# Row maxima of causal attention: one wide batch in four row tiles of TensorE in place of one chunk for each row block

### What is the reference?

```python
def _causal_attention(Q, K, V):
    scores = jnp.einsum('bhqd,bhkd->bhqk', Q, K) / jnp.sqrt(D)
    scores = jnp.where(causal, scores, -jnp.inf)
    probs = jax.nn.softmax(scores, axis=-1)
    return jnp.einsum('bhqk,bhkd->bhqd', probs, V)
...
xn = _layernorm(x)
x = x + _L0_attn_ref(xn, ...) + _L0_ffn_ref(xn, ...)
```

### What does the change do?

- The search multiplies only the high parts of q and k (32 rows) and not all 96. Four copies of the head's k lie in partitions 0-31, 32-63, 64-95 and 96-127 (`k_rep`), and beside each copy a quarter of the queries (`q_rep`: tile x has the row blocks x, x+4, x+8, ...). A batch of kind "rows" is four matmuls, one in each row tile of 32 rows, each 128 queries x 512 keys into a bank of its own, and one reduction over 128 x 4 x 512. There are 28 of these for each head, 2 of kind "rest" and 4 of kind "diag" (the masked blocks, computed as before over 96 rows), in place of 136 chunks.
- The four banks of the search are one set (the first head, with nothing beside it, alternates between two sets); the scores have two banks in place of three.
- The search for a head starts in slot 67 two heads ahead and ends in slot 64 of the head before; a batch comes behind the slot's product.
- `k_rep` and `q_rep` lie in buffers that only the last head's projection uses, two of each, and are loaded in tile 2 of the head two before.

```diff
@@ -627,38 +627,38 @@
 
 
 
-CHUNK_BLOCKS = QT // P
-
-
-def max_chunks():
-    chunks = []
-    for r in range(NB):
-        paired = r // 2 * 2
-        for j in range(0, paired, CHUNK_BLOCKS):
-            chunks.append(([r], j, min(CHUNK_BLOCKS, paired - j), True))
-        if r % (2 * TB) == 2 * TB - 2:
-            chunks.append((list(range(r - 2 * TB + 2, r + 1, 2)), None, 1, False))
-        if r % TB == TB - 1:
-            chunks.append(([r - 2, r], None, 2, False))
-    return chunks
+GROUPS = NB // TB
+HALF_GROUPS = GROUPS // 2
+
+
+def search_batches():
+    early, late = range(HALF_GROUPS), range(HALF_GROUPS, GROUPS)
+    rows = lambda groups: [("rows", g, j) for g in groups for j in range(g)]
+    return rows(early) + [("rest", 0, None)] + rows(late) + [("rest", 1, None)] \
+        + [("diag", g, None) for g in range(NB // (2 * TB))]
 
 
 PAIRS = score_pairs()
-CHUNKS = max_chunks()
+BATCHES = search_batches()
 NPAIR = len(PAIRS)
 NIT = 2 * NPAIR
 in_halves = lambda n: n % 3 != 0
 splits_before = lambda n: sum(1 for m in range(n) if in_halves(m))
 NSPLIT = splits_before(NIT)
-NCHUNK = len(CHUNKS)
+NBATCH = len(BATCHES)
 
 EARLY_Q = T - QT
 EARLY_K = T // 2
-LATE_CHUNK = min(c for c in range(NCHUNK) if CHUNKS[c][0][-1] * P >= EARLY_K)
-BANKS = 3
-MAXIMA = NB // CHUNK_BLOCKS + 1
-FIRST_SLOT = 3
-LAST_SLOT = NPAIR - 6
+LATE_BATCH = BATCHES.index(("rows", HALF_GROUPS, 0))
+DIAG_BATCH = BATCHES.index(("diag", 0, None))
+BANKS = 2
+TILES = P // D
+REST = GROUPS - 1
+DIAG = GROUPS
+MAXIMA = GROUPS + 1
+COPIES = (1 + TILES) * 16
+BEGIN_SLOT = NPAIR - 5
+END_SLOT = NPAIR - 7
 PV_LAG = 3
 OUT_LAG = 1
 NP_BUF = 6
...
@@ -675,25 +675,29 @@
     return sum(st[3] for st in PAIRS[n % NPAIR][1])
 
 
-def chunk_slots():
-
-    blocks_of = lambda chunk: len(chunk[0]) * chunk[2]
-    span = [width_of(n) if FIRST_SLOT <= n < LAST_SLOT else 0 for n in range(NPAIR)]
-    total, done, slot, slots = sum(blocks_of(c) for c in CHUNKS), 0, FIRST_SLOT, []
-    for chunk in CHUNKS:
-        while (done + blocks_of(chunk) / 2) * sum(span) >= total * sum(span[:slot + 1]) and slot < LAST_SLOT - 1:
-            slot += 1
-        slots.append(slot)
-        done += blocks_of(chunk)
+def batch_slots():
+
+    order = list(range(BEGIN_SLOT, NPAIR)) + list(range(END_SLOT))
+    span = [width_of(n) for n in order]
+    at, slots = 0, []
+    for c in range(NBATCH):
+        while (c + 0.5) * sum(span) >= NBATCH * sum(span[:at + 1]) and at < len(order) - 1:
+            at += 1
+        slots.append(order[at])
     return slots
 
 
-CHUNK_SLOT = chunk_slots()
-
-
-def chunks_at(slot):
-
-    return [c for c in range(NCHUNK) if CHUNK_SLOT[c] == slot]
+BATCH_SLOT = batch_slots()
+
+
+def batches_at(slot):
+
+    return [c for c in range(NBATCH) if BATCH_SLOT[c] == slot]
+
+
+def searched_in(head, slot):
+
+    return head + (2 if slot >= BEGIN_SLOT else 1)
 
 
 EARLY = H - 2
...
@@ -759,9 +763,13 @@
         parts = sb("parts", [P, RING, 4, QT], F32)
         early_sums = parts[0:EARLY * SPREAD, 0, 0:2, :]
         attn_part = sb("attn_part", [P, 2, 2, CC, QT], F16)
-        scores = [ctx.enter_context(nc.psum_tensor(f"scores{n}", [P, QT], F32)) for n in range(BANKS)]
-        search = [ctx.enter_context(nc.psum_tensor(f"search{n}", [P, QT], F32)) for n in range(BANKS)]
-        out_ps = [ctx.enter_context(nc.psum_tensor(f"out_ps{n}", [P, QT], F32)) for n in (0, 1)]
+        k_rep = [attn_part[:, b, :, :, :].rearrange("p k c q -> p (k c q)") for b in (0, 1)]
+        q_rep = [parts[:, 1, b, :].bitcast(F16) for b in (0, 1)]
+        search_ps = ctx.enter_context(nc.psum_tensor("search", [P, TILES, QT], F32))
+        other_ps = ctx.enter_context(nc.psum_tensor("scores_out", [P, 2 * BANKS, QT], F32))
+        search = [search_ps[:, n, :] for n in range(TILES)]
+        scores = [other_ps[:, n, :] for n in range(BANKS)]
+        out_ps = [other_ps[:, BANKS + n, :] for n in (0, 1)]
         probs_high = probs[:, :, :].rearrange("p b q -> p (b q)").bitcast(BF16)\
             .rearrange("p (b q two) -> p b q two", b=NP_BUF, two=2)
 
...
@@ -806,57 +816,78 @@
         block = ctx.enter_context(nc.Block())
 
 
-        def bank_of(base, c):
-
-            banks = search + scores if base is first else search
-            return banks[c % len(banks)]
-
-        def pe_search(pe, base, b, c):
-            rows, j, blocks, paired = CHUNKS[c]
-            bank = bank_of(base, c)
+        def search_set(base, c):
+
+            return other_ps if base is first and c % 2 else search_ps
+
+        def pe_search(pe, base, c):
+            kind, g, j = BATCHES[c]
+            b = base["buffer"]
+            banks = search_set(base, c)
             if c == 0:
-                pe.wait_ge(early_loaded[b], base["loads"][b])
+                pe.wait_ge(rep_early[b], base["copies"])
                 if base is not first:
                     pe.wait_ge(shift_ready, base["head"])
-            if c == LATE_CHUNK:
-                pe.wait_ge(late_loaded[b], base["loads"][b])
-            before = c - (2 * BANKS if base is first else BANKS)
-            if before >= 0:
-                pe.wait_ge(search_used, base["chunk"] + (before + 1))
-            if paired:
-                r = rows[0]
-                for h in HALVES:
-                    mm = nc.tensor.matmul(bank[h:h + 2 * D, 0:blocks * P],
-                                          q_sb[b][0:ROWS, r * P + h:r * P + h + 2 * D],
-                                          k_sb[b][0:ROWS, j * P:(j + blocks) * P], start=True, stop=True)
+            if c == LATE_BATCH:
+                pe.wait_ge(rep_late[b], base["copies"])
+            if c == DIAG_BATCH:
+                pe.wait_ge(early_loaded[b], base["loads"])
+                pe.wait_ge(late_loaded[b], base["loads"])
+            used = c - 1 if base is first else c
+            if used > 0:
+                pe.wait_ge(search_used, base["chunk"] + used)
+            if kind == "rows":
+                for x in range(TILES):
+                    tile = slice(x * D, (x + 1) * D)
+                    mm = nc.tensor.matmul(banks[:, x, :], q_rep[b][tile, g * P:(g + 1) * P],
+                                          k_rep[b][tile, j * QT:(j + 1) * QT], start=True, stop=True)
+            elif kind == "rest":
+                for a in range(HALF_GROUPS):
+                    group = g * HALF_GROUPS + a
+                    for x in (2, 3):
+                        tile, bank, col = slice(x * D, (x + 1) * D), 2 * x - 4 + a // 2, a % 2 * 2 * P
+                        mm = nc.tensor.matmul(banks[:, bank, col:col + 2 * P],
+                                              q_rep[b][tile, group * P:(group + 1) * P],
+                                              k_rep[b][tile, group * QT:group * QT + 2 * P],
+                                              start=True, stop=True)
             else:
-                width = blocks * P
-                for x, r in enumerate(rows):
-                    for h in HALVES:
-                        nc.tensor.matmul(bank[h:h + 2 * D, x * width:(x + 1) * width],
-                                         q_sb[b][0:ROWS, r * P + h:r * P + h + 2 * D],
-                                         k_sb[b][0:ROWS, (r + 1) * P - width:(r + 1) * P],
-                                         start=True, stop=False)
-                    for h in HALVES:
-                        mm = nc.tensor.matmul(bank[h:h + 2 * D, (x + 1) * width - P:(x + 1) * width],
-                                              keep["ident16"][:, h:h + 2 * D], keep["mask_qk"][:, :],
-                                              start=False, stop=True)
+                first_row = g * 2 * TB
+                for bank, rows, blocks in ((0, (0, 2, 4, 6), 1), (1, (1, 3), 2), (2, (5, 7), 2)):
+                    width = blocks * P
+                    for x, at in enumerate(rows):
+                        r = first_row + at
+                        for h in HALVES:
+                            nc.tensor.matmul(banks[h:h + 2 * D, bank, x * width:(x + 1) * width],
+                                             q_sb[b][0:ROWS, r * P + h:r * P + h + 2 * D],
+                                             k_sb[b][0:ROWS, (r + 1) * P - width:(r + 1) * P],
+                                             start=True, stop=False)
+                        for h in HALVES:
+                            mm = nc.tensor.matmul(banks[h:h + 2 * D, bank, (x + 1) * width - P:(x + 1) * width],
+                                                  keep["ident16"][:, h:h + 2 * D], keep["mask_qk"][:, :],
+                                                  start=False, stop=True)
             mm.then_inc(search_ready, 1)
 
         def dve_search(dve, base, c):
-            rows, j, blocks, paired = CHUNKS[c]
-            bank = bank_of(base, c)
+            kind, g, j = BATCHES[c]
+            banks = search_set(base, c)
             dve.wait_ge(search_ready, base["chunk"] + (c + 1))
-            if paired:
```

(116 more changed lines are left out.)

### What does the profiler show before the change?

One profiled execution on the slowest core, in us unless ns is written; L12 is line 12 of the kernel. 1 busy time (PEld: TensorE's weight loads), 2 busy tenths in 40 slices (PEclk: granted clock), 3 DMA queues, 4 the chain that ended last, 5 costly groups with the idle time before them and its releaser, 6 DMA issues.

```text
span 2955.5 us, 65153 instructions
## 1 busy us (share of the span) xinstructions
PE 2748.9 (93%) x21913; PEld 1753.7 (59%) x21936; DVE 1802.2 (61%) x2920; ACT 1497.5 (51%) x2830; POOL 1393.7 (47%) x846
## 2 busy tenths in 40 slices
PE   4899999999979999999999999999999999996785
PEld 1344444444424876777777778678677677773232
DVE  6633333333368876876877778678678677782543
ACT  4422222222302666666676666666666666764332
POOL 1000000000012776776777677677677677775443
PEclk9999999999966999999999999999999999998888
DMA  7211001100140112021121121120111211203443
GB/s 270 75 58 57 21 36 57 57 28 28 57 86 9 28 50 53 25 53 50 26 57 30 44 59 31 45 53 27 51 47 28 57 31 43 64 19 104 146 126 115
DMA packets 144873, 170.09 MB, mean 58 GB/s; under 512 B 75980, under 2 KB 93900, under 8 KB 144540
## 3 DMA queue, kind: packets, MB, share of 16 engines
q1 hardware_dynamic: 139628, 152.99, 17.8%
q10 hardware_dynamic: 4912, 12.87, 1.4%
HBM read 89.94 MB, written 75.76 MB: 56 GB/s over the span
## 4 chain that ended last, share of the span: by engine, by line
PE 58%; issue 5%; DVE 3%; POOL 3%; DMA 1%; ACT 1%; SPq 0%; POOLq 0%; ACTq 0%
PE out_ps L1016 15%; PE scores L975 14%; PE search L829 14%; PE out_ps L1004 10%; DVE row_max L851 3%; POOL probs_low L930 2%; PE search L836 2%; PE search L1062 1%; PE search L841 1%; POOL parts L951 1%; PE scores L980 1%; PE out_ps L998 1%; DMA parts<-inverse_scratch 0%; ACT probs L1166 0%; DVE v_parts L1111 0%
## 5 line engine op out<-in xcount | busy, mean ns | idle before, releaser
L930 POOL TENSOR_TENSOR probs_low<-probs 128x1024 f16<-128x1024 f32 (+2 forms) x768 | 1296.4, 1703 | 605.0 <-ACT probs L1166 540.2
L1166 ACT ACTIVATE probs<-scores 128x512 f32<-128x512 f32 (+3 forms) x2304 | 1173.7, 561 | 717.7 <-PE scores L975 476.2
L851 DVE TENSOR_REDUCE row_max<-search 128x1 f32<-128x512 f32 (+1 forms) x1983 | 1193.9, 651 | 370.2 <-PE search L829 362.3
L975 PE MATMUL scores<-q_sb,k_sb 97*64 97x512 f16 (+3 forms) x4608 | 1056.6, 366 | 61.1 <-ACT probs L1166 39.3
L829 PE MATMUL search<-k_sb,q_sb 96*64 96x512 f16 (+1 forms) x3966 | 905.6, 376 | 18.2 <-POOL v_parts L915 12.9
L975 PEld LDWEIGHTS scores<-q_sb,k_sb 97*64 97x64 f16 x4608 | 431.4, 110 | 250.6 <-ACT probs L1166 81.0
L1016 PE MATMUL out_ps<-probs,v_parts 128*64 128x512 bf16 (+3 forms) x3072 | 560.3, 365 | 0.0
L829 PEld LDWEIGHTS search<-k_sb,q_sb 96*64 96x64 f16 x3966 | 386.5, 111 | 142.8 <-DVE row_max L851 35.5
L1004 PE MATMUL out_ps<-probs,v_sb 128*64 128x512 f32 (+1 forms) x1536 | 462.2, 593 | 0.0
L1016 PE MATMUL out_ps<-probs_low,v_parts 128*64 128x512 f16 (+3 forms) x1536 | 394.6, 354 | 0.0
L909 POOL MEMSET k_sb<- 1x4096 f16 x2 | 7.0, 3507 | 739.4 <-POOLq L51 739.3
(11 more groups left out here) (134 smaller groups left out, 1843.9 us busy)
## 6 DMA issues: line engine op xcount, KB each, us to landing
out_scratch<-out_sb SPq DMA_DIRECT2D x120, 256.0 KB
qk_scratch<-qk_part SPq DMA_DIRECT2D x128, 128.0 KB, 2.0
v_scratch<-v_rows SPq DMA_DIRECT2D x32, 512.0 KB, 2.6
v_sb<-v_scratch SPq DMA_DIRECT2D x16, 1024.0 KB, 11.1
parts<-out_scratch SPq DMA_DIRECT2D x32, 512.0 KB
k_sb<-qk_scratch SPq DMA_DIRECT2D x96, 128.0 KB, 2.6
q_sb<-qk_scratch SPq DMA_DIRECT2D x48, 224.0 KB, 3.9
x_sb<-in_x SPq DMA_DIRECT2D x8, 1024.0 KB, 14.3
```

The source lines that it names most:

```text
L851: ins = nc.vector.reduce_max(row_max[:, rows[0], j // CHUNK_BLOCKS:j // CHUNK_BLOCKS + 1], bank[:, 0:blocks * P], AX.X)
L930: nc.gpsimd.tensor_tensor(probs_low[:, buf, 0:width], probs[:, n % NP_BUF, 0:width], probs_high[:, n % NP_BUF, 0:width, 1], ALU.subtract)\
L975: mm = nc.tensor.matmul(bank[h:h + 2 * D, 0:width], k_sb[s][0:ROWS + 1, j * P + h:j * P + h + 2 * D], q_sb[s][0:ROWS + 1, i * QT + q0:(i + ...
L1166: nc.scalar.activation(probs[:, n % NP_BUF, col:col + width], scores[m % BANKS][:, 0:width], ACT.Exp, scale=EXP_SCALE).then_inc(exp_done, 1)
```

### How long did it take before?

| what | value |
|---|---|
| median of the time (lowest to highest) | 2955.1 us (2951.21 to 2958.13) |
| profiled execution, its own time | 2957.36 us |
| its span in the profile | 2955.5 us |
| PE / PEld busy | 2748.9 us (93%) / 1753.7 us (59%) |
| DVE / ACT / POOL busy | 1802.2 us (61%) / 1497.5 us (51%) / 1393.7 us (47%) |

### What happened to the run time?

Change in run time: +1.0%.

The changed kernel takes 2983.9 us (2980.7 to 2988.7), the kernel before, on the same chip, 2953.2 us: a ratio of 1.0104, 95% interval 1.0082 to 1.0125. It is 1% slower, where 6% faster was forecast.

What follows compares the result with a forecast made beforehand. TensorE was taken to bound the attention phase; a head falls from 115.4 to 103 us (115.4 - 27 + 9 = 97, plus 4 and 2 for waits), so 2955 - 185 = 2770 us, 2720 to 2850 in 8 of 10 cases.

Steps and rivals of the forecast that it cites:

- the 185 us that the change was forecast to gain: Whole kernel: 12.4 us less a head times 15 heads, 186 us; the sum was 2955 - 185 = 2770 us.
- The forecast of a head: Loop over heads: 103 us a head, 12.4 less than 115.4, from 97 of TensorE's work plus 4 and 2 given back.
- TensorE bounds the kernel; the chunks cost it 27 us a head.: Attention phase: TensorE's search matmuls wait for nothing; about 124 chunks a head, a pair in 0.22 us, cost 27 us.
- The row tiles run side by side, a batch takes 0.3 us.: Search: four matmuls take 0.22 us plus a little for four weight loads, 0.3; 28 batches with the rest, 9 us a head.
- TensorE's work is then 97 us a head.: TensorE in a head: 115.4 - 27 for chunks + 9 for batches and the rest; masked blocks cost what they did.
- Two score banks give back 4 us a head.: Slots without a search or single-precision product: no faster than about 1.23 us against 1.1 of TensorE's work, some 4 us a head.
- A batch needs the reduction before it, and the wait is 2 us a head.: Search banks: reduction 2.25 us, batches some 2.8 us apart; TensorE, in order, holds now and then, 2 us a head.
- The strongest way to the other side: the row tiles run one after another.: Search: 0.86 us a batch, matmuls cost 25 us again, plus both waits; 118 us a head, 2995 us; slower given 0.07.
- Outside the 15 heads the forecast had gains and losses: First search gains 10 us, next head's first batches behind it take 5 to 8; last head loses a few by two banks.

### Why was the prediction wrong?

Main cause. The change takes work from TensorE, but pays for its four search banks with a score bank and with the second buffer of the search, and it moves the search out from between the score steps. TensorE, which goes in program order, then stands for two other engines: for ScalarE, until a score bank is free, and for VectorE, until the search banks are. With a third score bank and a reduction of a quarter of the length the kernel took 2754.6 us in place of 2983.9: 105.0 us a head in place of 117.8. The two waits are 12.8 us a head, 193 us in 15 heads. That is more than the 185 us that the change was forecast to gain; the forecast had put 6 us a head on them. (This run left a part of the search out. The short reduction also sped up the first head's search by 40 us, which is not in the 193.) The forecast of a head was 103 us, 14.4 us too little before rounding: 6.8 are the two waits, 3.6 the batches, and 4 were not traced to anything in the changed kernel.

Point by point:

- "TensorE bounds the kernel; the chunks cost it 27 us a head." Right: from the start of each of the chunks' matmuls to the start of the next matmul, the trace of before has 26.4 us a head. (The count was off, but not the cost: there are 128 such chunks a head, 16 of them half as wide, and 12 of the masked blocks, 140 in all and not 136.) Without the two waits the head fell by 10.4 us, from 115.4 to 105.0, with the batches in.
- "The row tiles run side by side, a batch takes 0.3 us." The mechanism was right, the size was off. From batch to next matmul are 0.32 us, but another 0.09 us is lost in front of it, so a batch costs 0.41 us. It costs that with two tiles as with four. 28 batches are 11.5 us a head and not 8.4, and the two of kind "rest" 1.1 and not 0.6.
- "TensorE's work is then 97 us a head." Measured without the waits: 105.0, 7.6 more than the sum of its terms. 3.6 us are the batches. Of the other 4, some 1.6 are the second stand at the turn of the loop, which the changed kernel doesn't have; the rest stays open. The masked blocks are not the reason: from start to start they took 4.6 us a head where they had taken 5.7. It may be that the chunks had covered short waits that show once they are gone; no run tried that.
- "Two score banks give back 4 us a head." This term was mis-sized: a third bank alone was worth 6.7 us a head (2880.3 us). The estimate held a slot of steady length, 1.23 us against 1.1, against ScalarE's two exponentials, 0.13 us a slot. The trace shows some 26 slots a head whose two score steps take some 0.25 us more than the 0.43 to 0.46 of the others. What the estimate didn't see is the order of the work. Before, a chunk stood between the slot's two score steps and gave ScalarE time to free the second bank; with the old search, two score banks instead of three cost only 1.9 us a head (2981.2 us). The change moves the search behind the product. With the batch put back between the score steps the whole kernel took 2926.3 us, 3.7 us a head less, and was then 0.9% faster than before.
- "A batch needs the reduction before it, and the wait is 2 us a head." Mis-sized as well: a short reduction alone was worth 5.2 us a head (2869.0 us). The 2.25 us forecast for the reduction was right (2.29), and "now and then" was right too: in 500 us 32 of 115 batches were released by the end of a reduction, and the matmuls of 20 stood, 17.1 us in all, or 4.0 us a head. What failed is the size of a stand. The term held the reduction, 2.25 us, against a mean distance of 2.8 us between batches. But with the two steps from engine to engine (0.06 us from the end of a reduction to the batch, 0.45 from the batch to its reduction) a turn takes 2.80 us, and the distances are spread: batches are placed by the width of the scores, and at the diagonal, where the scores are narrow, they come closer in time. With the short reduction 34 of 124 distances were under 2.80 us, down to 1.61. So the stands are few and long: a batch behind such a slot, at 1564.85 us, let TensorE stand 0.92 us for VectorE.
- "The strongest way to the other side: the row tiles run one after another." It was the wrong rival: the kernel did end on the slower side, with the tiles side by side. The right one was in the prediction's own terms, each too small.
- Outside the 15 heads the forecast had gains and losses that come to about nothing. They did better than that: the first head's search was over 6.1 us earlier and what follows the last transpose was 5.5 us shorter.

The sum for a head, then: 115.4 before, 27 less for the chunks, 12.6 more for the batches and the two of kind "rest", 12.8 more for the two waits are 113.8. The 117.8 measured leave the same 4 us open.

### What carries over to other kernels?

Count banks as time. A buffer that two engines hand to and fro costs, at each turn, the slower engine's work and both steps between them; here 0.5 us on top of 2.3. Hold that against the shortest distances between turns and not against their mean: here the turn of 2.8 us was shorter than the mean distance (117.8 us for 34 batches are 3.5), and the close ones still cost some 4 to 5 us a head. Idle time of the weight loads is not a wait until it is compared with a run in which nothing holds them. And before filler work is taken out of a queue or moved, see which wait it covers: what remains must still lie between the step that fills a buffer and the step that needs it back.

### What did the runs show of the hardware?

A group of matmuls in 32-row tiles took 0.32 us to the next matmul with two tiles, with three and with four, against 0.22 us for a pair of matmuls over 96 rows, each on half of the columns. The group also began 0.31 us after the start of a pass that takes 0.22. So a group costs some 0.2 us more than a pair, which falls on going to row tiles and back, and two tiles cost as much as four. The hand-over of the banks took 0.06 us from the end of a reduction to the batch that waited for it, and 0.45 us from the start of a batch to its reduction. In these traces the group's weight loads start with its first matmul (90 ns each); whether that is what the 0.09 us are wasn't tried.
